# Three steps of attention given to another engine in the early rounds, and a maximum written as one reduction

### What is the reference?

```python
def attention(x):                       # x: (16, 256, 256) bf16, after a layer norm
    q = relu(x @ Wq.T + bq); k = relu(x @ Wk.T + bk); v = relu(x @ Wv.T + bv)   # 2 heads of 128
    attn = softmax(einsum('bhqd,bhkd->bhqk', q, k) / sqrt(128), axis=-1)
    return relu(einsum('bhqk,bhkd->bhqd', attn, v) @ Wo.T + bo)

def experts(x):                         # 8 experts, hidden width 688, float32
    top_v, top_i = top_k(x @ router_w.T, 2)
    combine = sum(one_hot(top_i, 8) * softmax(top_v)[..., None], axis=1)
    y = einsum('etf,ehf->eth', silu(x @ gate_w) * (x @ up_w), down_w)   # for each expert
    return einsum('te,eth->th', combine, y)

x = x + layernorm(attention(layernorm(x)))
x = x + layernorm(experts(layernorm(x)))
```

### What was edited?

In rounds 0 to 5 ScalarE multiplies the softmax numerators by the reciprocal sums (part 6), multiplies the first norm's differences by the reciprocal deviation (part 0, ahead of its other work there) and takes the maximum of v and zero (part 11). VectorE stops before these three. In all rounds the softmax maximum is one reduction over the scaled scores in place of two pairwise maxima and a reduction.

```diff
--- before.py
+++ after.py
@@ -99,7 +99,6 @@
         pace = sb("pace", [P, 3], bf16)
         minus_half = sb("minus_half", [P, TAIL_ROWS], fp32)
         tail_var = sb("tail_var", [P, 3, TAIL_ROWS], fp32)
-        sm_fold = sb("sm_fold", [P, 4, P], bf16)
         sm_max = sb("sm_max", [P, 4], fp32)
         sm_total = sb("sm_total", [P, 4], fp32)
         sm_sum = sb("sm_sum", [P, 4], bf16)
@@ -629,6 +628,12 @@
                 for p in range(12):
                     if runs_tiles(m):
                         tile_third(m, p // 3, p % 3)
+                    if p == 0 and has(i, 0) and before_tiles(i):
+                        act.wait_ge(c_ln1, (i + 1) * LN_LINKS)
+                        xn3 = rows(xn[:, :])
+                        for t in range(ROW_TILES):
+                            ins = act.activation(xn3[:, t, :], xn3[:, t, :], ACT.Copy, scale=ln_inv[:, 0, t:t + 1])
+                        ins.then_inc(s_xn, 1)
                     if p == 0 and has(i, 2):
                         act.wait_ge(s_o_ps, i - 1)
                         wait(act, s_xf, i - 2)
@@ -658,6 +663,12 @@
                         wait(act, s_y_ps, i - 1)
                         act.wait_ge(s_v_ps, i + 1)
                         act.activation(v_sb[:, par, :], ps_v, ACT.Copy).then_inc(s_v_raw, 1)
+                    if p == 6 and has(i, 1) and before_tiles(i):
+                        act.wait_ge(c_sm, i * SM_LINKS)
+                        p4 = probs[:, :].rearrange("p (u n) -> p u n", u=4)
+                        for u in range(4):
+                            ins = act.activation(p4[:, u, :], p4[:, u, :], ACT.Copy, scale=sm_inv[:, u:u + 1])
+                        ins.then_inc(s_p, 1)
                     if p == 8 and has(i, 1) and before_tiles(i):
                         act.wait_ge(s_pT_ps, i)
                         wait(act, s_y_ps, i - 1)
@@ -670,6 +681,10 @@
                         act.wait_ge(s_y_ps, i)
                         wait(act, s_o_ps, i - 1)
                         act.activation(yT[:, :], ps_y, ACT.Copy).then_inc(s_y, 1)
+
+                    if p == 11 and has(i, 0) and before_tiles(i):
+                        act.wait_ge(s_v_sum, i + 1)
+                        act.activation(v_sb[:, par, :], v_sb[:, par, :], ACT.Relu).then_inc(s_v, 1)
 
                     unit = split_unit(i, p, 1)
                     if unit is not None:
@@ -988,10 +1003,7 @@
                 dve.wait_ge(s_s, 2 * i)
                 link(dve.tensor_scalar(probs[:, :], probs[:, :], SCALE_BF16, None, ALU.mult))
                 p4 = probs[:, :].rearrange("p (u n) -> p u n", u=4)
-                fold = sm_fold[:, :, :]
-                link(dve.tensor_tensor(fold, p4[:, :, 0:P], p4[:, :, P:2 * P], ALU.max))
-                link(dve.tensor_tensor(fold[:, :, 0:P // 2], fold[:, :, 0:P // 2], fold[:, :, P // 2:P], ALU.max))
-                link(dve.tensor_reduce(sm_max[:, :], fold[:, :, 0:P // 2], AX.X, ALU.max))
+                link(dve.tensor_reduce(sm_max[:, :], p4, AX.X, ALU.max))
 
             def softmax_differences():
                 p4 = probs[:, :].rearrange("p (u n) -> p u n", u=4)
@@ -1005,6 +1017,8 @@
                 link(dve.tensor_reduce(sm_total[:, :], p4, AX.X, ALU.add))
                 link(dve.tensor_copy(sm_sum[:, :], sm_total[:, :]))
                 link(dve.reciprocal(sm_inv[:, :], sm_sum[:, :]))
+                if before_tiles(i):
+                    return
                 for u in range(4):
                     ins = dve.tensor_scalar(p4[:, u, :], p4[:, u, :], sm_inv[:, u:u + 1], None, ALU.mult)
                 ins.then_inc(s_p, 1)
@@ -1170,7 +1186,10 @@
                     n, k = p // 3, p % 3
                     if p == 0 and has(i, 0):
                         wait(dve, s_xT_ps, i)
-                        norm_rows(link0, 0, i, x3, [lambda t: xn3[:, t, :]], xn3).then_inc(s_xn, 1)
+                        if before_tiles(i):
+                            norm_rows(link0, 0, i, x3, [], xn3)
+                        else:
+                            norm_rows(link0, 0, i, x3, [lambda t: xn3[:, t, :]], xn3).then_inc(s_xn, 1)
                     if p == 1 and has(i, 2):
                         output_bias(i, link2)
                     if p == 2 and has(i, 1):
@@ -1284,7 +1303,7 @@
 
 EPS_BF16 = 1.0013580322265625e-05
 SCALE_BF16 = 0.08837890625
-LN_LINKS, SM_LINKS, OUT_LINKS, RT_LINKS, SEND_LINKS, SEL_LINKS = 3, 7, 9, 9, 6, 13
+LN_LINKS, SM_LINKS, OUT_LINKS, RT_LINKS, SEND_LINKS, SEL_LINKS = 3, 5, 9, 9, 6, 13
 ROUNDER = 1.5 * 2 ** 23
```

### Where does the old version spend its time?

The page is one execution under the profiler, slowest core; times in us unless marked ns, Lnnn a source line. Parts: engine busy times, 40 slices in busy tenths (PEclk is TensorE's granted clock), DMA queues, the critical chain, the costliest instruction groups (busy, mean ns, idle before and its releaser), DMA issues.

```text
span 747.5 us, 16426 instructions
## 1 busy us (share of the span) xinstructions
PE 631.8 (85%) x3770; PEld 419.9 (56%) x3771; DVE 482.6 (65%) x1982; ACT 362.1 (48%) x1024; POOL 262.8 (35%) x420
## 2 busy tenths in 40 slices
PE   2878773799999999999999999999989999999100
PEld 1434332467667676666767676666656666666100
DVE  3699889887887978787797877855612222222394
ACT  3666454465564646556464655544423333333044
POOL 5032331341533434152343424334441111111296
PEclk9899886799999999999999999999999999999655
DMA  7987110333434354344435434444444334433883
GB/s 219 306 252 224 39 37 7 128 126 122 159 141 147 121 170 141 115 154 139 149 112 169 138 121 151 139 139 153 152 131 159 122 126 149 147 122 139 314 331 140
DMA packets 50461, 113.05 MB, mean 151 GB/s; under 512 B 7245, under 2 KB 29903, under 8 KB 50400
## 3 DMA queue, kind: packets, MB, share of 16 engines
q1 hardware_dynamic: 40304, 82.21, 32.9%
q0 software_dynamic: 10096, 30.17, 12.7%
HBM read 98.45 MB, written 20.46 MB: 159 GB/s over the span
## 4 chain that ended last, share of the span: by engine, by line
PE 65%; DVE 16%; issue 7%; ACT 6%; DMA 3%; POOL 2%; POOLq 0%; ACTq 0%; DVEq 0%; SPq 0%
PE bank L736 28%; PE bank L759 22%; PE bank L746 6%; PE bank L797 2%; DVE gu_w L1230 2%; DMA gu_w<-in_gate_up_dram 2%; DVE tail_stats L1262 2%; ACT L599 1%; DVE gu_w L1258 1%; ACT work L649 1%; PE bank L878 1%; PE bank L722 1%; DVE ln_stats L968 1%; POOL dispatched L529 1%; PE bank L894 1%
## 5 line engine op out<-in xcount | busy, mean ns | idle before, releaser
L736 PE MATMUL bank<-gu_w,xT_buf 128*128 x1278 | 284.5, 359 | 1.3 <-DVE xT_buf L1144 0.9
L759 PE MATMUL bank<-down_w,hT 128*128 128x256 f32 (+2 forms) x852 | 224.0, 385 | 1.0 <-ACT y_buf L614 1.0
L599 ACT ACTIVATE gated_hidden<-bank 128x230 f32<-128x230 f32 (+1 forms) x213 | 77.4, 363 | 254.9 <-PE bank L736 254.7
L736 PEld LDWEIGHTS bank<-gu_w,xT_buf 128*128 128x128 bf16 x1278 | 121.7, 97 | 105.3 <-issue 3.8
L1153 DVE TENSOR_TENSOR gated_hidden<-gated_hidden,bank 128x230 f32<-128x230 f32 (+1 forms) x213 | 82.6, 389 | 138.3 <-ACT gated_hidden L599 134.7
L759 PEld LDWEIGHTS bank<-down_w,hT 128*128 128x128 f32 (+2 forms) x852 | 146.1, 191 | 15.8 <-issue 2.9
L489 POOL TENSOR_TENSOR pace<-half 128x1 bf16<-128x1 bf16 x103 | 22.0, 213 | 199.6 <-ACT y_buf L614 189.0
L511 POOL TENSOR_TENSOR ln_var<-ln_mv,eps 128x2 bf16<-128x2 bf16 x48 | 9.1, 190 | 223.3 <-DVE ln_mv L972 223.2
L746 PE MATMUL bank<-identf,gated_hidden 128*128 128x128 f32 (+2 forms) x426 | 82.0, 274 | 6.1 <-ACT hT L607 4.5
L746 PEld LDWEIGHTS bank<-identf,gated_hidden 128*128 128x128 f32 (+2 forms) x426 | 56.6, 135 | 41.3 <-issue 9.9
L520 POOL DMA_INDIRECT expert_out<-y_buf,meta x71 | 71.7, 1010 | 14.1 <-issue 6.6
(11 more groups left out here) (161 smaller groups left out, 847.5 us busy)
## 6 DMA issues: line engine op xcount, KB each, us to landing
down_w<-in_down_dram SPq DMA_DIRECT2D x71, 768.0 KB, 4.4
gu_w<-in_gate_up_dram POOLq DMA_DIRECT2D x8, 1376.0 KB, 11.9
gu_w<-expert_out SPq DMA_DIRECT2D x16, 512.0 KB, 10.2
gu_w<-in_gate_up_dram POOLq DMA_DIRECT2D x8, 688.0 KB, 15.0
tile_rows<-dispatched SPq DMA_DIRECT2D x71, 65.0 KB, 3.5
work<-in_base_dram SPq DMA_DIRECT2D x32, 128.0 KB, 4.2
out_dram<-gu_w SPq DMA_DIRECT2D x8, 512.0 KB, 2.6
residual<-work SPq DMA_DIRECT2D x16, 128.0 KB
```

The costliest lines, as they stand in the source:

```text
L599: act.activation(gated[:, k, 0:w], ps_gu[k][:, 0:w], ACT.Silu).then_inc(s_gated, 1)
L736: last = pe.matmul(ps_gu[k][:, 0:w], xT_buf[:, n % 2, q // PARTS, :], gu_w[:, bass.ds(first + q, 1), THIRD_AT[k]:THIRD_AT[k] + w] .rearran ...
L759: last = pe.matmul(ps_out, hT[0:size, k, q, :], down_w[0:size, n % 2, at:at + DIM], start=(k == 0 and q == 0), stop=(k == 2 and q == 1))
```

### How fast was the old version?

| | |
|---|---|
| time, median of 3 runs | 749.33 us (748.33 to 749.46) |
| the profiled execution's own time | 749.29 us, span 747.5 us |
| busy over the span | PE 85%, DVE 65%, ACT 48%, POOL 35% |
| 80 to 100 us: busy of 20 us | PE 17.44, DVE 16.96, ACT 11.28 |
| 120 to 140 us: busy of 20 us | PE 6.05, DVE 18.41, ACT 7.71 |
| 200 to 300 us: busy of 100 us | PE 98.61, DVE 80.97, ACT 54.58 |
| softmax maximum, 30 to 165 us, mean of one | L992 425 ns, L993 292 ns, L994 419 ns |

### Did it help?

The edit cost 0.89% of the run time.

The changed kernel takes 754.66 us, the median of 4 runs (753.67 to 756.43), against 749.39 us (748.33 to 749.57). The medians differ by 5.3 us. The ratio of the runs is 1.0089, 95% interval 1.0067 to 1.011, which is 5.0 to 8.2 us: the kernel became slower. The profiled execution took 753.67 us, with a span of 751.9 us against 747.5.

The account below looks back on a forecast made before the run. A wait chain from the quotients over TensorE and ScalarE back to VectorE bounds the early rounds; TensorE bounds later ones. Three full rounds 4.5 us, round 1 about 0.9, round 5 about +0.5: together +6, 755.2 us, range 751.5 to 758.5.

Parts of the forecast that it names:

- The quotients were priced at 0.85 us a round: Softmax quotients, rounds without tiles: ScalarE takes about 1.85 us for four, ending 0.85 us later than VectorE's 1.07.
- VectorE's relief in round 5: Round 5, without weight splits: VectorE spared about 1.2 us, nearly cancelling ScalarE's later work, leaving about +0.5 us.
- The step that ScalarE's copy of the output projection would stand behind the norm's products: First norm: ScalarE waits for differences, does two products, then that copy; bias addition starts 0.65 us later a round.
- That the maximum of v brings nothing: Rounds without tiles: the maximum of v leaves VectorE in its idle time, so no gain.
- That the softmax maximum as one reduction changes nothing: Softmax maximum on VectorE: one reduction of 1024 elements costs 1.21 us against about 1.2 for three instructions; no change.
- The strongest way to the other side: VectorE's load sets these rounds, ScalarE's delays hidden: about 1.8 us saved in each of five, about 740 us; faster 0.08.

### Why the time rose, and where the forecast was off

The main cause is the softmax quotients on ScalarE. With them alone, and the loop of VectorE's program kept at its place, the kernel takes 1.0093 of the time before (1.0076 to 1.0109), as much as the whole change (1.0089, 1.0067 to 1.011). In rounds 1 to 4 of those without tiles, where weights are split beside attention, the chain runs from the quotients to TensorE's transposes and back to VectorE through ScalarE. ScalarE needs 1.70 us for the four quotients where VectorE needed 1.07, so every round's transposes start later: 3.41 us behind the start of the softmax sum instead of 2.79 in round 4. What VectorE saved there it spent waiting for that same chain: in round 4 it waits 3.4 us between the softmax sum and the router's comparisons, 2.4 us before. A second, smaller cause is the place of the first norm's products in ScalarE's queue; these products alone cost 0.28%.

- The forecast was 755.2 us, and 754.66 was measured. The direction and its reason, ScalarE's slower quotients and its full queue ahead of VectorE, held. That the sum came out so closely is in part luck. The forecast put all 6 us into the rounds without tiles and nothing behind them. In the traces the first tile starts 2.8 us late, and 1.6 us come later, 1.1 of them in the first tiles. The delays in rows of VectorE and ScalarE add up to about 5 us in the rounds without tiles, near the forecast. TensorE gave 2.6 us of that back, because its granted clock was higher in that execution: behind the transposes of round 1 it needed 5.93 us at 1.00 instead of 7.44 at 0.77, and in rounds 2 to 5 together 21.23 us instead of 22.29. The forecast had no term for this, and it is no effect of the change: the traced kernel with both maxima alone has 5.75 us in round 1, and the whole change with the norm's products moved back in ScalarE's queue has 7.44.
- The quotients were priced at 0.85 us a round (1.85 less 1.07 is 0.78), 3.5 to 4 us in all when VectorE's relief in round 5 is taken off. In the rows this was nearly right: 0.7 us a round (13.84 against 11.00 us in rounds 2 to 5), 0.8 in round 1, and 0.9 given back in round 5, where the chain lay on VectorE before, 2.7 us in all. But with the quotients alone the kernel lost 6.3 us by its medians. Where the other 3 to 4 us come from stays open. TensorE's clock, which the forecast left out, is a candidate: in the traced execution it was 0.51 instead of 0.72 in the 6 us behind round 2's transposes and 0.50 instead of 0.77 in the first 6 us of the tiles, where 1.5 us were lost. Against it stands the kernel with the norm's products alone: its clock was as low there (0.50 and 0.55) and also over all of its runs (on average 0.930 against 0.935 before; with the quotients alone 0.931 against 0.936), and yet it lost only 0.28%. The Trainium skill, "TensorE: Matmul & The Clock Gate", section "What's actually happening", has the clock fall to 1.2 GHz after idling and return to 2.4 GHz after sustained work. The trace of the kernel before agrees: 0.50 from 120 to 140 us, where TensorE was busy for 6.05 us of 20, and 1.00 from 200 to 300 us, where it was busy for 98.61 of 100.
- The step that ScalarE's copy of the output projection would stand behind the norm's products was right in kind and a little large: 0.65 us a round was forecast, 0.45 was measured (VectorE waits 0.79 us for the copy, and is spared the products). Alone these products cost 0.28% (0.13 to 0.42). That it is the place in the queue is shown by moving them behind the copies: in the trace there are then 3.3 us less between the differences and the bias addition in four rounds, and the whole change takes 1.005 of the time before (1.0031 to 1.007).
- That the maximum of v brings nothing held within what runs resolve: alone, 1.0002 (0.9988 to 1.0017). Its reason, VectorE's idle time, does not hold in round 5, where VectorE's own work is the chain; the trace shows 0.28 us saved there, 0.04%.
- That the softmax maximum as one reduction changes nothing was the step that missed. Its duration was as forecast, 1.22 us. The Trainium skill, "VectorE: DVE Perf Modes", section "The perf-mode tier table", has a reduction run in the slowest mode for every type and pairwise operations on bf16 at up to twice that; the trace agrees, with 1.22 us for 1024 elements reduced and 0.425 us for 512 results of the pairwise maximum. But both maxima alone made the kernel faster, 0.997 (0.9954 to 0.9987). VectorE runs the rounds with tiles as a loop, and in that kernel its waits without a releaser at the jump back of the loop were gone (0.8 us instead of 9.7) and 26 instruction packets were moved instead of 41. That this gave the 0.3% is argued, not shown: before, TensorE lost only 0.3 us by those waits, and in the whole change they are 9.7 us again.
- The strongest way to the other side, VectorE's load setting the length of these rounds (740 us), is refuted by every kernel that relieved VectorE of the quotients or the norm's products: all were slower.

The three parts measured alone add up to +0.93 + 0.28 - 0.30 = +0.91%, and the whole change to +0.89%. With intervals of 0.15 to 0.2 each, that is no proof that nothing else is at work. In the traces of rounds 2 to 5 they do not add up: 2.55 and 3.1 us alone, 2.9 together, mostly because of the clock behind the transposes in the whole change's trace (21.23 us against 23.01 and 23.63).

### What carries over to other kernels?

Follow the chain past the instruction you move: relief of a busy engine is worth nothing where it then waits for the very result that was moved to a slower engine. In an engine that works in program order, put a piece of work that waits for another engine behind the copies that this engine could already make; here that was worth 0.4% for the same work. And do not read a part of 0.5% from one trace: the same piece of TensorE's work took 5.75 or 7.44 us here by the clock granted in that execution, with or without the change, so compare rows that the clock does not touch, and medians of several runs.

### What was not expected of the hardware?

VectorE runs the rounds with tiles as a loop over pairs of rounds. Taking 20 instructions out of its program ahead of that loop made the unchanged loop slower by 16 us, about 5 us at each of three jumps back. This was seen with the quotients alone on ScalarE. VectorE then waited 7.9 to 8.6 us there, with no releaser in the profile, instead of 3.0 to 3.5. With 20 fills of one column added, so that the loop started at instruction 594 again, the waits went back to 10.4 us in all. That the place of the loop makes the difference is shown by this; that the wait is the loading of instructions is inferred. With the loop at 583 (the norm's products alone) the waits were 10.0 us in all. With the loop 8 instructions shorter and at 576 (the two maxima alone) they were 0.8 us, and as short but at 545 (the whole change) 9.7 us. The packets of the instruction queue were 44 at 574, 41 at 594, 583 and 545, and 26 at 576. The Trainium skill, "Runtime: NRT & Kernel Launch", section "Instruction fetch mechanics", says that a taken branch to a target outside the two blocks held makes the engine fetch its block before it can go on. The counts of packets agree in direction: 15 fewer where the waits were gone, 3 more where they were longest. Which positions cost 8, 3 or no microseconds was not settled. In comparing two kernels with a loop, look at this wait first, since an edit far from the loop can move it.
